# A state-space scan and routed attention on one core: two row tiles of each state on VectorE and two on ScalarE and GpSimd, with the sixteen steps dealt out anew

## The edit

Each step now reads tiles 0 and 1 on VectorE (y has two tiles) and tiles 2 and 3 on ScalarE and GpSimd. The router's weights, instead of multiplying token rows that TensorE then transposes, are transposed themselves (`rw`, 16 rows), stored to DRAM and spread over partitions by four DMAs (`spread_rw`); the attention's product is made transposed (atT, with v laid twice side by side), and GpSimd multiplies the two straight into mixT. The scale of the scores goes into the copy of q with its sign turned, so that one minimum replaces maximum and scaling. The tables are changed: experts 6 to 15 instead of 7 to 15, three late experts instead of two, and other steps for the output tiles. The statistics of the input move from step 0 to step 13 of the pass before, half of the gating's end by one step, and the semaphore increments of `stand`, which nothing waits for, go.

```diff
-EXPERTS_AT = {7: [0, 1], 8: [2], 9: [3], 10: [4], 11: [5, 6], 12: [7], 13: [8, 9], 14: [10, 11], 15: [12, 13]}
-LATE_AT = {0: [14], 3: [15]}
+EXPERTS_AT = {6: [0], 7: [1], 8: [2], 9: [3], 10: [4], 11: [5], 12: [6, 7], 13: [8], 14: [9, 10], 15: [11, 12]}
+LATE_AT = {0: [13], 2: [14], 3: [15]}
+LATE_COMBINE_AT = {1: [13], 2: [14], 3: [15]}
-TURN_AT = {0: 0, 1: 1, 3: 2, 5: 3}
-OUT_AT = {1: 0, 2: 1, 4: 2, 6: 3}
+MIX_AT = {2: 2, 3: 3}
+OUT_AT = {0: 0, 1: 1, 4: 2, 5: 3}
...
# SyncE, pass i (new)
+                    wait_read(e, i, "rw")
+                    e.dma_start(rw_rows, rwT[:]).then_inc(rw_stored, 16)
+                    wait(e, rw_stored, (i - 1) * 16)
+                    for k in range(2):
+                        wait_filled(e, i, "pv" if k else "pt23")
+                        for odd in range(2):
+                            rows = rw_rows.rearrange("(j h) t -> h j t", h=2)[odd][:, k * 2 * P:(k + 1) * 2 * P]
+                            e.dma_start(spread_rw[odd * HD:(odd + 1) * HD, k],
+                                        rows.partition_broadcast(HD)).then_inc(rw_spread[k], 16)
+                if "prepare" in on and (not isinstance(i, int) or i >= 0):
+                    spread(i, NS // BG - 1)
...
# GpSimd
-                g.tensor_tensor(yside[:], y_next[:, 1:4, :] if n == 0 else yside[:], ytmp[:, n % 2],
+                g.tensor_tensor(yside[:], y_next[:, 2:4, :] if n == 0 else yside[:], ytmp[:, n % 2],
                                 ALU.add).then_inc(added_c, 1)
-                g.tensor_tensor(mix[:, t % 2], at[:, t, :].unsqueeze(1).broadcast_to([P, NE, HD]),
-                                rwn[:, t, :].unsqueeze(2).broadcast_to([P, NE, HD]),
-                                ALU.mult).then_inc(mixed, 1)
+                g.tensor_tensor(mixT[:, t % 2], atT[:, t * P:(t + 1) * P].unsqueeze(1).broadcast_to([P, KO, P]),
+                                spread_rw[:, t // 2, :, t % 2 * P:(t % 2 + 1) * P], ALU.mult).then_inc(mixed, 1)
...
# ScalarE
-                for t in (2, 3, 1):
-                    if t == 1:
-                        act.wait_ge(read_out, read_by_vector(i, n, 0))
-                    ins = a.activation(ytmp[:, n % 2, t - 1, :], hT[t // 2][:, t % 2 * D:(t % 2 + 1) * D], ACT.Copy,
+                for t in (2, 3):
+                    ins = a.activation(ytmp[:, n % 2, t - 2, :], hT[1][:, (t - 2) * D:(t - 1) * D], ACT.Copy,
                                        scale=(c_next if n < 2 else ccur)[:, t, n:n + 1])
...
-                        for k in range(2):
-                            what = f"mix{t}.{k}"
-                            empty(i, what, mixT[:, t % 2, 4 * k:4 * k + 4, :],
-                                  shared(what)[:].rearrange("p (c m) -> p c m", c=4))
...
# VectorE
-                for t in (2 * k, 2 * k + 1) if n == NS - 1 else (0,):
-                    start = yside[:, t - 1, :] if t > 0 else y_next[:, 0, :] if n == 0 else y[:]
-                    ins = w.scalar_tensor_tensor(out=x2a[:, t, :] if n == NS - 1 else y[:], in0=hT[k][:, (t % 2) * D:(t % 2 + 1) * D],
+                src = yside if k == 1 else y_next if n == 0 else y
+                dst = x2a if n == NS - 1 else y
+                for t in (2 * k, 2 * k + 1):
+                    start = src[:, t - 2 * k, :]
+                    ins = w.scalar_tensor_tensor(out=dst[:, t, :], in0=hT[k][:, (t % 2) * D:(t % 2 + 1) * D],
                                                  scalar=(c_next if n < 2 else ccur)[:, t, n:n + 1], in1=start,
                                                  op0=ALU.mult, op1=ALU.add)
...
-                                w.tensor_reduce(mx[:, t:t + 1], shared(f"s{t}")[:, 0:(t + 1) * P], AX_X,
-                                                ALU.max).then_inc(vec_att, 1)
-                                w.tensor_scalar(nb[:, t:t + 1], mx[:, t:t + 1], -(HD ** -0.5), None,
-                                                ALU.mult).then_inc(vec_att, 1)
+                                w.tensor_reduce(nb[:, t:t + 1], shared(f"s{t}")[:, 0:(t + 1) * P], AX_X,
+                                                ALU.min).then_inc(vec_att, 1)
...
# TensorE
-                        ins = m.transpose(shared(what)[:, c * P:(c + 1) * P],
-                                          mix[:, t % 2, e:e + 2, :].rearrange("p e d -> p (e d)"), ident[:])
...
-                                    ins = m.matmul(shared("pv")[:, t * HD:(t + 1) * HD], pt[:, j, t * P:(t + 1) * P],
-                                                   qkv[:, j, 2 * HD:3 * HD], start=j == 0, stop=j == t)
+                                ins = m.matmul(shared("pv")[:, j * P:L],
+                                               vv[:, j].rearrange("p h d -> p (h d)"), pt[:, j, j * P:L], start=j == 0, stop=j == T - 1)
```

More of the change, by code:

```diff
@@ L66, in steps_of @@
             uses += [(f"e{e}.{k}", "attend", n) for k in range(2)]
-        uses += {3: [("xh.0", "project", n), ("xh.1", "project", n)], 5: [("logit", "project", 7)]}.get(n, [])
+        uses += {2: [("xh.0", "project", n), ("xh.1", "project", n)], 4: [("logit", "project", 6)]}.get(n, [])
         uses += {5: [("q", "attend", n), ("k", "attend", n)], 6: [("s0", "attend", n), ("s1", "attend", n)],
-                 8: [("s2", "attend", n), ("s3", "attend", n)], 11: [("pt1", "attend", n), ("pt0", "attend", n)],
+                 8: [("s2", "attend", n), ("s3", "attend", n)],
+                 11: [("rw", "attend", n), ("pt1", "attend", n), ("pt0", "attend", n)],
                  12: [("pt23", "attend", n)], 13: [("pv", "attend", n)]}.get(n, [])
-        if n in TURN_AT:
-            uses += [(f"mix{TURN_AT[n]}.{k}", "output", n) for k in range(2)]
         if n in OUT_AT:
@@ L130 @@
 ACT_SPLIT = ["hi0", "hi1", "hi2", "hi3"]
-VEC_STAT = ["stats", "aggr", "eps", "quot", "recip", "half", "corr", "rsq"]
+VEC_STAT = ["aggr", "eps", "quot", "recip", "half", "corr", "rsq"]
 ACT_STAT = ["ln", "y0"]
@@ L137 @@
             "kept", "sum", "rsum", "rw"]
-VEC_ATT = ["mx0", "nb0", "mx1", "nb1", "mx2", "nb2", "mx3", "nb3", "rinv"]
+VEC_ATT = ["nb0", "nb1", "nb2", "nb3", "rinv"]
 OFF = list(range(NS - 1))
@@ L216, in scan_attention_kernel @@
         u = sb("u", [P, CH, L])
-        y = sb("y", [P, D])
+        y = sb("y", [P, 2, D])
         ccur = sb("ccur", [P, T, NS])
@@ L220, in scan_attention_kernel @@
         v = sb("v", [P, 4, CH, L])
-        ytmp = sb("ytmp", [P, 2, T - 1, D])
-        yside = sb("yside", [P, T - 1, D])
+        ytmp = sb("ytmp", [P, 2, 2, D])
+        yside = sb("yside", [P, 2, D])
         h = sb("h", [P, 2, CH, L])
         x2a = sb("x2a", [P, T, D])
-        xhi = sb("xhi", [P, CH, L], F16)
-        xlo = sb("xlo", [P, CH, L], F16)
+        xhi = sb("xhi", [P, 2, CH, L], F16)
+        xlo = sb("xlo", [P, 2, CH, L], F16)
         top8 = sb("top8", [P, T, 8])
@@ L241, in scan_attention_kernel @@
         x2c = late[:, 2 * T * L + T * D:].rearrange("p (t c) -> p t c", t=T)
-        mix = late[:, 0:2 * NE * HD].rearrange("p (k e d) -> p k e d", k=2, e=NE)
+        spread_rw = late[:, 0:2 * T * L].rearrange("p (k j c) -> p k j c", k=2, j=KO)
+        rw_rows = nc.dram_tensor("rw_rows", (NE, L), F32, kind="Internal").ap()
         wraw = late[:, 0:CH * NE * QKV].rearrange("p (h c) -> p h c", h=CH)
@@ L253, in scan_attention_kernel @@
         rwn = sb("rwn", [P, T, NE])
-        at = sb("at", [P, T, HD])
+        rwT = sb("rwT", [NE, L])
+        atT = sb("atT", [P, L])
+        vv = sb("vv", [P, T, 2, HD])
         mixT = sb("mixT", [P, 2, KO, P])
@@ L276, in scan_attention_kernel @@
         vec_stat, act_stat = sem("vec_stat"), sem("act_stat")
+        x_stats, x2_stats = sem("x_stats"), sem("x2_stats")
         act_prep, pool_prep = sem("act_prep"), sem("pool_prep")
@@ L287, in scan_attention_kernel @@
         rw_kept, rwn_done = sem("rw_kept"), sem("rwn_done")
+        rw_stored, rw_spread = sem("rw_stored"), [sem(f"rw_spread{k}") for k in range(2)]
+        v_twice = sem("v_twice")
         mixed = sem("mixed")
-        passed = sem("passed")
         mb_full = [sem(f"mb{k}_full") for k in range(BANKS)]
@@ L403, in one @@
                     spread(-1, 1)
[L404 to L408, removed]
                 if isinstance(i, int) and i == 0:
@@ L442, in one @@
                     wait_read(e, i, "dtl")
-                    stand(e)
                     for g in range(NS // BG):
                         wait(e, b_spread[g], (i + 1) * 16)
-                        stand(e)
                     e.dma_start(b_rows, dtl[RANK:RANK + NS, :]).then_inc(b_kept, 16)
                     wait(e, b_kept, (i + 2) * 16)
-                    for g in range(NS // BG if not isinstance(i, int) or i >= 0 else 1):
-                        spread(i, g)
+                    spread(i, 0)
+                    if i + 2 < NB:
+                        e.wait_ge(pool_prep, step(POOL_PREP, "yinit", i + 1))
+                        load_x(i + 2)
+                    for g in range(1, NS // BG - 1 if i >= 0 else 1):
```

(124 more changed lines are left out.)

35 lines of the change are left out of this document (10 added, 25 removed).

## The program it belongs to

```python
# layer 1: selective scan over 512 tokens, 16 states per channel
x = layernorm(x0); xp = x @ W_x.T                 # 64 (dt) + 16 (B) + 16 (C)
dt = softplus(xp[..., :64] @ W_dt + b_dt); A = -exp(A_log)
h = exp(dt * A) * h + dt * B * x                  # per token, channel, state n
y = sum_n(h * C[n]);  x1 = x0 + y + x * D_param
# layer 2: attention whose q, k, v and output are sums over 16 experts
z = layernorm(x1)
rw = softmax over the chosen experts of gating(z)             # tokens x 16
q, k, v = sum_e rw[e] * (z @ Wq[e]), ...                      # 64 wide each
attn = softmax(causal(q @ k.T / 8)) @ v
out = x1 + sum_e (attn * rw[e]) @ Wo[e]
```

## Where the time went without the edit

| | before |
|---|---|
| median of the runs | 1615.97 us |
| profiled execution: its own time, its span | 1615.82 us, 1613.9 us |
| granted TensorE clock, mean | 0.94 |
| busy: TensorE, VectorE, ScalarE, GpSimd | 84%, 80%, 58%, 79% of the span |
| bytes moved by DMA | 125.02 MB |

### One profiled run, no edit

How to read it: one execution, slowest core, us unless ns; L and a number is a source line. 1 busy time by engine, 2 the same in 40 slices (tenths; PEclk the granted TensorE clock), 3 DMA queues, 4 the chain that set the end, 5 groups by cost and what they waited for, 6 DMA issues and landing times.

```text
span 1613.9 us, 31443 instructions
## 1 busy us (share of the span) xinstructions
PE 1361.8 (84%) x11380; PEld 1188.0 (74%) x11380; DVE 1289.8 (80%) x2871; ACT 941.3 (58%) x2014; POOL 1267.1 (79%) x638
## 2 busy tenths in 40 slices
PE   2345859898998989898998999898898989999997
PEld 1334848778787877878787787878787787878885
DVE  3867888889888888888888898988888888889530
ACT  2666556574757566574756657575756657474212
POOL 3998878897988887998888899788888799786011
PEclk9955979999999999999999999999999999999998
DMA  4231312131130213113130313113021311210101
GB/s 156 89 144 41 131 42 106 41 119 67 40 146 28 119 41 146 41 72 114 41 145 2 145 41 119 67 40 146 33 114 41 145 41 75 98 40 2 40 1 39
DMA packets 40794, 125.02 MB, mean 77 GB/s; under 512 B 6145, under 2 KB 23746, under 8 KB 32194
## 3 DMA queue, kind: packets, MB, share of 16 engines
q1 hardware_dynamic: 40642, 123.03, 20.2%
HBM read 80.03 MB, written 8.91 MB: 55 GB/s over the span
## 4 chain that ended last, share of the span: by engine, by line
PE 56%; DVE 18%; ACT 12%; issue 8%; POOL 4%; DMA 1%; SPq 0%; DVEq 0%; ACTq 0%; POOLq 0%
PE mb L1114 25%; PE mb L1146 12%; DVE h L875 8%; PE hT L1102 8%; ACT ytmp L601 4%; DVE acc L919 3%; PE mb L1123 3%; PE mb L1218 2%; POOL v L482 2%; POOL yside L494 2%; ACT mixT L616 2%; ACT abar L587 2%; PE mb L1252 1%; PE mb L1244 1%; PE mb L1156 1%
## 5 line engine op out<-in xcount | busy, mean ns | idle before, releaser
L875 DVE TENSOR_TENSOR_SCAN h<-abar,v 128x512 f32<-128x512 f32 x512 | 620.1, 1215 | 10.3 <-POOL v L482 10.3
L587 ACT ACTIVATE abar<-dt,negA 128x512 f32<-128x512 f32 x480 | 333.8, 696 | 400.6 <-DVE h L875 400.4
L1114 PE MATMUL mb<-whi,xhi 128*128 128x192 f16 x2048 | 517.4, 253 | 20.2 <-ACT acc L643 15.3
L494 POOL TENSOR_TENSOR yside<-yside,ytmp 128x768 f32<-128x768 f32 x224 | 410.4, 1832 | 155.7 <-ACT ytmp L601 155.3
L482 POOL TENSOR_TENSOR v<-u,bb 128x1024 f32<-128x1024 f32 x224 | 531.0, 2375 | 0.0
L1114 PE MATMUL mb<-wlo,xhi 128*128 128x192 f16 x2048 | 516.5, 252 | 0.0
L1114 PE MATMUL mb<-whi,xlo 128*128 128x192 f16 x2048 | 516.0, 252 | 0.0
L1102 PE MATMUL hT<-ident,h 128*128 128x128 f32 x2048 | 296.9, 291 | 148.4 <-ACT ytmp L601 97.1
L919 DVE SCALAR_TENSOR_TENSOR acc<-mb,rws,acc 128x192 f32<-128x192 f32 x896 | 315.5, 412 | 125.6 <-PE mb L1114 116.5
L1102 PEld LDWEIGHTS hT<-ident,h 128*128 128x128 f32 x2048 | 246.4, 150 | 187.2 <-DVE h L875 150.9
L601 ACT ACTIVATE ytmp<-hT,ccur 128x256 f32<-128x256 f32 x624 | 248.9, 465 | 49.5 <-PE hT L1102 27.8
(11 more groups left out here) (134 smaller groups left out, 1410.4 us busy)
## 6 DMA issues: line engine op xcount, KB each, us to landing
bb<-b_rows SPq DMA_DIRECT2D x64, 1024.0 KB, 6.0
xt<-x_dram SPq DMA_DIRECT2D x16, 512.0 KB, 5.2
dt<-dt_next SPq DMA_DIRECT2D x16, 512.0 KB, 2.9
u<-u_next SPq DMA_DIRECT2D x16, 512.0 KB, 4.1
late<-x2a SPq DMA_DIRECT2D x16, 512.0 KB, 2.9
late<-late SPq DMA_DIRECT2D x16, 512.0 KB, 4.1
out_dram<-outt SPq DMA_DIRECT2D x16, 512.0 KB, 3.0
late<-Wqkv_dram SPq DMA_DIRECT2D x1, 3072.0 KB, 11.2
```

Of the source, the lines that this page charges most:

```text
L494: g.tensor_tensor(yside[:], y_next[:, 1:4, :] if n == 0 else yside[:], ytmp[:, n % 2], ALU.add).then_inc(added_c, 1)
L587: a.activation(abar[half][:], src[:, half, :], ACT.Exp, scale=negA[:, half, n:n + 1]).then_inc(abar_done, 1)
L875: w.tensor_tensor_scan(h[:, n % 2, half, :], abar[half][:], v[:, n % 4, half, :], 0.0, ALU.mult, ALU.add).then_inc(scan_done, 1)
L1114: ins = m.matmul(dst, s[:, c, t * P:(t + 1) * P], wt[:, c, e * QKV:(e + 1) * QKV], start=j == 0, stop=j == len(parts) - 1)
```

## On the chip

Change in run time: +4.8%.

The changed kernel takes 1693.33 us (median, 1691.98 to 1694.47) against 1615.41 us before: the ratio is 1.0485, 95% interval 1.0464 to 1.0506, so it is 78 us slower. The profiled execution has a span of 1691.3 us.

What follows compares the result with a forecast made beforehand. VectorE, at about 83 us a pass and some 87 with issue gaps, becomes the floor; 91.5 falls to about 88 us a pass, 51 us over fifteen or sixteen passes, giving 1565 us, between 1515 and 1625.

Steps and rivals of the forecast that it cites:

- The sum: Whole pass: from 91.5 to about 88 us, 3.3 us times fifteen or sixteen passes, 51 us saved.
- Gains of 6 us on ScalarE's scaling and 9 us on GpSimd's addition: Fifteen steps a pass: scaling falls from three tiles to two, about 0.4 us each; the 1832 ns yside addition shrinks by a third.
- VectorE's second tile: VectorE reads a second tile in fifteen steps, 0.38 us each on the chain, adding 5.7 us a pass.
- the strongest way to slower: Later steps: 0.38 us lands nine times a pass, relief elsewhere buys nothing; about 1670 us. Chance of slower overall 0.16.
- TensorE relieved by two experts: Steps from seven on: two experts, 1.98 us each, move out, where TensorE runs almost without a gap.
- The spread weights' DMA: Reading the spread weights adds 2 MB of DMA a pass, off the path unless GpSimd waits at step 14.
- Products for the heads: GpSimd's four products, 1906 ns before, read two full operands and should cost about 2375 ns, 2 us more.

## Looking back

### Why the prediction was wrong

**The main cause of the measured 78 us** is that the new tables make TensorE claim PSUM banks that VectorE frees late. Output tile 1 took in step 1 the bank of an expert that VectorE summed only in step 1, and output tile 3 took in step 5 the bank of output tile 2, which VectorE emptied only in step 5. TensorE stood 4.5 and 3.8 us, then ran the product at a mean granted clock of 0.57 and 0.53 in 6.4 and 6.8 us instead of 3.7; the transposes of the scan were queued behind it, and VectorE stood for them in turn. With the expert summed one step earlier the changed kernel took 1655.91 us instead of 1693.33, with the tile emptied one step earlier 1667.43, with both 1624.62: 69 of the 78 us. A third slip is of the same kind: the change had moved the transposes of the normalised rows into the step in which ScalarE makes the rows, and TensorE waited 1.2 us for them in a pass. With these transposes also put back one step later it took 1605.26 us, 0.64% less than the kernel before (0.44 to 0.84%).

The order of the work is what makes one late bank cost so much. The transposes' input was ready at 890.5 us, and they started at 897.45, when the product before them had been issued. The Trainium skill's page "TensorE: Matmul & The Clock Gate" says under "Step-by-step: what each phase is for" that matmuls stay in program order and only weight loads are pulled ahead. The trace agrees with that.

The granted clock was 1.00 for one output tile and 0.50 at the start of the next, behind 4.5 us of idle time. The same page of the Trainium skill, under "A second HAM failure mode: psum-queue depth-cycling", tells of a kernel whose short idle times between groups, as it cycles through PSUM banks, swing the clock between its two levels. The trace shows such a swing here.

Point by point:

- *The sum, from 91.5 to about 88 us a pass, bounded by VectorE's own work (83 us, 87 with its gaps).* This is the step that failed. The pass went from 92.2 to 99.1 us. VectorE's work was sized well (83.4 us a pass measured), but that is only a floor: it says that the pass cannot be shorter, not that it will be that short. The sum put TensorE's waits for banks at nothing; the two came to 8.3 us of standing and 5.8 us of slower products in one pass. The prediction read which experts and tiles move to which step, and did not ask which bank each claims and in which step that bank is freed.
- *Gains of 6 us on ScalarE's scaling and 9 us on GpSimd's addition a pass.* The work did shrink, GpSimd's addition from 1832 to 1273 ns, but no gain came of it. With the split of the tiles alone, in the kernel before, GpSimd was busy 128 us less and ScalarE 72 us less, and the time did not move (1617.93 against 1616.29 us). TensorE's 97.1 us of waiting for ScalarE's scaling were down to 1.2 us there, and its wait for the scans had grown from 44.4 to 129.1 us. That run gives VectorE the second tile as well, so it shows the two together.
- *VectorE's second tile, 5.7 us a pass, as the strongest way to slower, ending at 1670 us in the nine later steps.* The direction came true and the time came near (1693.33 us), but by luck: the loss lies elsewhere. With the split alone VectorE had 88 us more work and the time stayed. Eight steps did grow by 0.4 us each, six of them later ones, but the steps in which VectorE had stood waiting took that back. After the change steps 8 to 15 went from 45.7 to 44.9 us; the loss is in steps 0 to 7, from 46.5 to 54.1.
- *TensorE relieved by two experts in the later steps, 4 us.* Steps 7 to 15 took 52.3 us before and 52.7 after, so none of it arrived.
- *The spread weights' DMA off the path.* In the full passes it was: GpSimd waited for it three times in the run, 29.2 us in all, of which 17.0 and 11.9 us fall behind the last full pass. At the end of the run one such transfer, 7.4 us, lies on the chain; start, last pass and drain together lost 3.7 us.
- *Products for the heads at about 2375 ns.* Measured 2360. The reason given, two full operands, is not what the kernel has: one input is broadcast. The price was right because one input of v is broadcast too.

What stays open: with the three waits moved the pass is 92.0 us at 83.2 us of VectorE work, so the 88 us that the prediction wanted did not come even then. One more wait, of the first expert for the bank with the router's weights, was moved without effect: in the kernel with both banks freed early the time was 1622.66 us with the move and 1624.62 us without. What fills the 9 us between 92.0 and 83.2 was not isolated; VectorE's longest wait left with the three moved is the one for the experts' products, 75.8 us in the run. Nor did each single saving reach the wait that it removed: the wait of 4.4 us gave 2.7 us a pass, since part of it moved to a later step.

### What to carry to other kernels

When work is moved between steps and buffers are handed out in rotation, write down for each use which earlier use held the same buffer, which engine frees it and in which step; a use that claims its buffer in the step in which another engine frees it is a stall for all that is queued behind it. Do this before adding up busy times: an engine at 80% took 88 us more work for nothing, and a one-step slip in a table cost 37 us. A wait that is taken away can give less than its length, because another takes over: here 2.7 of 4.4 us, and nothing for the wait of the first expert.

### What the runs showed of the hardware

The clock nearly doubled what a stall cost TensorE: in step 5 it stood 3.8 us, and then the product took 6.78 us instead of 3.70, 3.1 us more. In step 1 the granted clock stayed at 0.50 for the first 4 us of the product's 6.4. The mean over the run does not tell such stalls apart: it was 0.907 after the change and 0.906 with both banks freed early, which took 69 us less. On GpSimd a product of 128x1024 took 1906 ns with both inputs broadcast, and 2360 to 2378 ns with only one of them broadcast; an addition with none took 2364.
